# Moving a state addition on VectorE directly behind the scans that feed it

**Profiler page.** How to read it: one execution, slowest core, us unless ns; L and a number is a source line. 1 busy time by engine, 2 the same in 40 slices (tenths; PEclk the granted TensorE clock), 3 DMA queues, 4 the chain that set the end, 5 groups by cost and what they waited for, 6 DMA issues and landing times.

```text
span 1021.7 us, 36074 instructions
## 1 busy us (share of the span) xinstructions
PE 946.5 (93%) x11828; PEld 761.6 (75%) x11828; DVE 793.2 (78%) x4906; ACT 535.9 (52%) x3058; POOL 385.6 (38%) x899
## 2 busy tenths in 40 slices
PE   1799999999999999999999999999999999999988
PEld 1676778777777777777778777777777777777666
DVE  3656677888888888888888888888888888776653
ACT  2633444555555555555555555555555555444343
POOL 7323232535353443435352535343343423221222
PEclk9999999999999999999999999999999999999999
DMA  7000000000000000000000000000000000000000
GB/s 222 4 2 4 2 5 3 5 3 3 7 3 7 3 7 3 7 3 8 3 7 2 6 4 2 7 3 7 3 8 3 4 3 5 2 5 2 4 2 6
DMA packets 11726, 9.93 MB, mean 10 GB/s; under 512 B 1970, under 2 KB 10516, under 8 KB 11540
## 3 DMA queue, kind: packets, MB, share of 16 engines
q1 hardware_dynamic: 11540, 7.63, 2.6%
HBM read 6.58 MB, written 1.05 MB: 7 GB/s over the span
## 4 chain that ended last, share of the span: by engine, by line
PE 68%; DVE 17%; issue 5%; POOL 5%; ACT 4%; POOLq 0%; DVEq 0%
PE gu L885 23%; PE dn L907 21%; PE zb L931 19%; DVE hist L773 8%; ACT feed L578 4%; DVE feed L797 3%; POOL rt_exps_a L429 2%; DVE hidden L750 2%; DVE w_lo L741 1%; PE zb L814 1%; DVE coef L640 1%; PE zb L823 1%; PE zb L820 1%; PE zb L844 1%; PE zb L817 1%
## 5 line engine op out<-in xcount | busy, mean ns | idle before, releaser
L578 ACT ACTIVATE feed<-zb 128x4 f32<-128x4 f32 x2048 | 288.8, 179 | 429.9 <-PE zb L931 425.3
L773 DVE TENSOR_TENSOR_SCAN hist<-coef,feed 128x23 f16<-128x23 f32 x2048 | 338.5, 203 | 134.5 <-ACT feed L578 103.8
L885 PE MATMUL gu<-xs,w_hi 128*128 128x256 f16 (+3 forms) x2160 | 425.8, 267 | 5.3 <-DVE w_lo L741 4.0
L907 PE MATMUL dn<-wd,hidden 128*128 128x128 f32 (+1 forms) x2028 | 419.6, 295 | 7.6 <-DVE hidden L750 4.8
L931 PEld LDWEIGHTS zb<-hist,wh_hi 128*128 128x128 f16 x4096 | 263.7, 96 | 185.8 <-DVE hist L773 156.4
L931 PE MATMUL zb<-hist,wh_hi 128*128 128x2 f16 x4096 | 342.9, 169 | 35.8 <-DVE hist L773 27.3
L907 PEld LDWEIGHTS dn<-wd,hidden 128*128 128x128 f32 (+1 forms) x2028 | 299.3, 190 | 18.9 <-DVE hidden L750 6.3
L885 PE MATMUL gu<-xs,w_lo 128*128 128x256 f16 (+3 forms) x1080 | 285.2, 267 | 0.0
L931 PE MATMUL zb<-hist,wh_lo 128*128 128x2 f16 x2048 | 272.2, 164 | 0.0
L750 DVE SCALAR_TENSOR_TENSOR hidden<-gu,silu 128x128 f32<-128x128 f32 (+1 forms) x864 | 235.9, 274 | 27.3 <-ACT silu L589 26.6
L797 DVE TENSOR_TENSOR feed<-hist 128x16 f32<-128x16 f16 x1104 | 212.0, 192 | 40.5 <-DVE hist L773 1.6
(11 more groups left out here) (125 smaller groups left out, 587.9 us busy)
## 6 DMA issues: line engine op xcount, KB each, us to landing
w<-expert_gate SPq DMA_DIRECT2D x4, 352.0 KB, 6.1
w<-expert_up SPq DMA_DIRECT2D x4, 352.0 KB, 6.5
x<-x SPq DMA_DIRECT2D x32, 32.0 KB, 2.1
wd<-expert_down SPq DMA_DIRECT2D x4, 256.0 KB, 6.3
out<-acc_b SPq DMA_DIRECT2D x32, 32.0 KB, 1.8
wd<-expert_down SPq DMA_DIRECT2D x2, 192.0 KB, 7.3
wi<-w_in SPq DMA_DIRECT2D x1, 256.0 KB
w<-shared_gate SPq DMA_DIRECT2D x1, 176.0 KB, 2.4
```

The lines of the kernel that those rows point to most:

```text
L578: act.activation(c_slots, z.unsqueeze(2).to_broadcast([P, SEQS, 2]), ACT.Tanh, scale=1.0 / Z_SCALE).then_inc(c_ready[l], 1)
L773: dve.tensor_tensor_scan(out=hist[:, place(g, l):place(g, l) + STATE - 1], data0=at_step(coef[l][d % 2], t), data1=feed[g % 2][:, l].rearr ...
L885: mm = pe.matmul(dst, part[g][:, r], src[:, low, c], start=(g == 0 and p == 0), stop=(p == last), skip_group_check=True)
L907: mm = pe.matmul(dn[win.parity(w + e)][:, cols[h]], hidden[win.parity(w + j)][0:n, cols[h]], wd[0:n, j, :], start=(ch == 0 and h == first) ...
```

**Starting point.**

| | before |
|---|---|
| median of 3 runs | 1023.96 us (1023.78 to 1025.24) |
| the profiled execution: own time, span | 1023.82 us, 1021.7 us |
| TensorE matmuls (PE) busy | 946.5 us, 93% |
| VectorE (DVE) busy | 793.2 us, 78% |
| ScalarE (ACT) busy | 535.9 us, 52% |
| GpSimd (POOL) busy | 385.6 us, 38% |
| share of the chain that ended last | PE 68%, DVE 17%, issue 5%, POOL 5%, ACT 4% |
| scans (L773) | 2048, mean 203 ns |
| additions (L797) | 1104, mean 192 ns |
| multiplications into `hidden` (L750) | 864, mean 274 ns |

**Reference program.**

```python
x = x + 0.5 * ffn(layernorm(x))       # shared expert + 8 experts, top 2, width 352
x = x + rnn(layernorm(x))             # two layers, each with the loop below
x = x + 0.5 * ffn(layernorm(x))

def step(h, uv_t):                    # one token, both sequences; 1024 steps in order
    u_t, v_t = uv_t
    gate = sigmoid(u_t)
    cand = tanh(v_t + h @ W_h.T + b_h)
    h_new = gate * cand + (1.0 - gate) * h
    return (h_new, h_new @ W_out.T + b_out)
```

**Modification.** The addition and the waits on `h_ready` ahead of it move from the end of the half-step's work to directly behind the two scans. The multiplications, the norms, gates, the join and the input of the feed-forwards of the same half-step are issued behind it. The operations, their shapes and their semaphores are the same; the other engines' programs are the same.

```diff
@@ VectorE, window(), for k in range(HALVES) @@
                                 initial=0.0, op0=ALU.mult, op1=ALU.add).then_inc(h_ready[l], 1)
+                    if g is not None:
+                        for l in range(LAYERS):
+                            if layer_step(g, l):
+                                dve.wait_ge(h_ready[l], h_count(g, l) + 1)
+                        h_slots = feed[(g + 1) % 2][:, :, :, 0:SLOTS:SLOTS // COPIES]
+                        dve.tensor_tensor(h_slots, both_states(g, HI),
+                                          both_states(g, LO), ALU.add).then_inc(fed, 1)
                     for h in "ab":
                         for j, w, on in jobs_at(win, k, MULTIPLY[h]):
...
                     if win.active(2, TILES):
                         ffn_input(win, "a", k, BASE_FA, 2)
-                    if g is not None:
-                        for l in range(LAYERS):
-                            if layer_step(g, l):
-                                dve.wait_ge(h_ready[l], h_count(g, l) + 1)
-                        h_slots = feed[(g + 1) % 2][:, :, :, 0:SLOTS:SLOTS // COPIES]
-                        dve.tensor_tensor(h_slots, both_states(g, HI),
-                                          both_states(g, LO), ALU.add).then_inc(fed, 1)
```

**After the run.** The edit cost 7.4% of the run time.

The changed kernel takes 1100.09 us (1097.34 to 1103.72, 4 runs) against 1024.60 us before: a ratio of 1.0738, 95% interval 1.0697 to 1.078, so 75.5 us or 7.4% slower. The profiled execution took 1103.72 us, with a span of 1101.7 us. It was forecast slower, but at 1062 us, with 8 chances in 10 between 1034 and 1085.

A forecast was written before the change was run, and what follows sets the result against it. A recurrence of about 0.8 us a step bounds the kernel's middle, TensorE leading, VectorE nearly as full. About half of 85 us VectorE time, plus a few us, less slack: 1024 + 38 = 1062 us, 8 in 10 between 1034 and 1085.

The forecast's parts named there:

- What the change does to a step: VectorE, steps with work on both sides of the old addition: what followed it starts 0.18 us later.
- How many steps: Steps with VectorE work on both sides: 10 of 18 in one stretch, say 470 over the kernel, 85 us.
- Which share shows: Of 85 us of VectorE time about half, exposed where next scans follow at once and TensorE has little other work.
- Other steps: Elsewhere a few us, less a little slack; about 0.05 us lost per step with work only ahead of the addition.
- The way to the other side: Early addition spares next scans a wait, 0.1 us in some 100 steps, TensorE's queue hiding the bubble: about 1015 us.

**Why the prediction was off by half.**

**The main cause.** Moving the addition directly behind the scans that feed it puts a wait for the completion of VectorE's own last instruction where nothing covers it. With that wait alone moved, and the addition left in its place, the kernel took 1095.37 us against 1023.00 (7.1% slower); with the addition moved but reading the states of the step before, so that it has nothing to wait for (and computes other values), it took 1013.08 us. The changed kernel takes 1100.09 us. So the wait is nearly all of the loss: 72.4 us with the wait alone, 75.5 us in the changed kernel.

Late multiplications are not what carries it. In a kernel with the addition behind the multiplications, TensorE waited for them as little as before (4.9 us), and it was still 2.3% slower; with the multiplications last it waited for them as long as in the changed kernel, and the loss was 3.2% and not 7.4%.

**What the change does to a step: right, a little small.** I had said that the addition would start 0.10 us behind the end of the scans and that work behind it, in steps with work on both sides of the old addition, would come 0.18 us later: 0.10 us of gap, and 0.08 us because an independent operation starts before its predecessor's end. In the trace after, the median gap over all 1104 steps is 0.10 us, in steps with other work ahead as in bare ones, and the work behind the old addition starts 0.20 us later (median of the 475 steps). In the same step of both traces the next scans start 0.90 us behind the last ones instead of 0.74, so 0.16 us show. The Trainium skill, Perfetto Trace Analysis, section "DVE / Act Engine Instruction (TENSOR_ADD, Activation, etc)", says that the reported end of an operation is the acknowledged write, at which its semaphore is updated, and that the next instruction may begin to read its data ahead once its predecessor has finished computing. By that an independent operation can start ahead of the reported end and one that waits cannot; this case's trace agrees, with 0.08 us ahead and 0.10 us behind.

**How many steps: right.** I had taken 470 steps with other VectorE work both ahead of and behind the old addition, from 10 of 18 in one stretch; the trace has 475. They carry 67.3 of the 78.9 us by which the run of 1104 steps grew from one trace to the other.

**Which share shows: wrong.** This is the step that failed: 470 steps at 0.18 us are 85 us of VectorE time, and I had charged half of it, because the next scans had to follow at once and TensorE had to be short of other work. No row stood behind that half. In 376 of the 475 steps (79%) the next scans stood directly behind other VectorE work, and these lengthened by 0.156 us each, 58.8 us in all; the other 99 by 8.5 us. Of 0.18 us a step 0.142 us shows, 79% and not half. The recurrence runs scans, matmuls, tanh, scans, and TensorE's program is in order, so a late scan is passed on unless TensorE is still busy with what stands ahead of its recurrent matmuls. TensorE's 93% of busy time said that it mostly would be, and it misled. That time was not all work that has to be done: with the wait alone moved the same 11828 matmuls kept TensorE busy for 997.5 us instead of 946.5 us, with the granted clock at 0.994, and with the addition moved but without its wait for 947.5 us. So most of the delay (51 of 72 us) stands in the profile as busy time and not as idle. The better guide stood in the kernel before: ahead of the scans only 417 idle times ended on the tanh in 1104 steps, and in 430 the scans started within 0.05 us of the VectorE work ahead of them (601 in the changed kernel).

**Other steps: undersized.** I had added a few us for them and taken off a little for slack, which left 38 us in all. They grew by 11.6 us (628 steps). The loss of 0.05 us that I had for steps with work only ahead of the addition did not come: 213 steps grew by 0.6 us together, as the wait behind the old addition is traded for one of the same length ahead of the new. The rest falls on steps whose order of VectorE work did not change at all. Two things reach into those. One is TensorE's granted clock, which was lower in parts of the run, told below: of the 11.6 us 4.7 stand in 19 steps that touch such a stretch. What the other is worth stays open. TensorE's down matmuls waited 25.9 us for the multiplications instead of 4.8 us. With the addition in its old place and the multiplications last that wait was 27.5 us and the kernel took 1055.16 us, which the completion wait does not explain alone (the steps that it should lengthen grew by 11.9 us).

**The way to the other side: open only without the wait.** I had named that an addition early in the step spares the next scans a wait behind it, for 1015 us if the gap cost nothing. With the wait left out, which the kernel can't do without and still compute the same, the new order did take 1013.08 us, 1% less than before. No run tells whether what I had named is what gained it. With the wait the same order takes 87 us more.

**Which work covered the wait.** With the addition behind the multiplications and ahead of the norms, gates and reciprocals, the kernel took 1046.91 us; the steps whose only cover had been that other work grew by 23 us. With the multiplications behind the addition and the other work ahead of it, it took 1055.16 us. Multiplications and the other work both served as cover between scans and addition; the changed kernel took it away everywhere.

**What to carry to other kernels.**

Here an instruction that reads what the same engine has just written cost more than its duration: put an independent one between the two, and do not move a consumer forward against its producer unless something is waiting for its result. Count a completion wait as the gap plus the overlap that is lost, here 0.10 + 0.08 us against an operation of 0.19 us, for every instance. When two engines alternate in a loop, a high busy share of one does not mean that delays of the other are hidden, and the busy time itself can grow with the delay (by 51 us here, for the same matmuls). Ask at each turn what ended the wait, and charge the full delay where the looping instruction stands directly behind other work.

**What the hardware showed that was not expected.**

A wait on the engine's own last instruction, with nothing to cover it, put off the instruction behind it by 0.18 us (median of the 689 steps with work ahead of the addition, with the wait alone moved). Rows of the kernel before had given that; how much of it shows in the time was not expected. The Trainium skill, VectorE: DVE Perf Modes, section "The DRAIN you can't avoid", tells of eight copies that took as long with a semaphore after each as with one after the last, so that the semaphore costs nothing extra. Here every scan updates its semaphore in both kernels, and what cost time was to wait for it directly behind the scans: 7.1% of the kernel with the wait alone moved. For a wait in this place the measurement decides.

The granted clock of TensorE fell in some stretches of the changed kernel. Before the longest its matmuls had been no less busy than over the whole span (92% against 91%). The execution in windows (us, then busy us and instructions of PE, PEld, DVE, ACT and POOL, the granted clock, DMA):

```profile
455.00:460.00 5.00, 4.90 (x66) 4.17 (x62) 3.67 (x23) 3.13 (x18) 0.91 (x2) 1.00 0.00 2
460.00:465.00 5.00, 4.40 (x50) 3.43 (x49) 3.84 (x23) 2.07 (x12) 1.14 (x2) 0.84 0.02 5
465.00:470.00 5.00, 5.00 (x49) 4.28 (x47) 3.29 (x21) 2.06 (x13) 1.74 (x4) 0.50 0.00 0
470.00:475.00 5.00, 5.00 (x50) 4.59 (x49) 3.45 (x21) 2.43 (x14) 0.91 (x2) 0.64 0.00 0
475.00:480.00 5.00, 4.69 (x57) 3.37 (x57) 3.96 (x27) 2.43 (x15) 1.20 (x2) 1.00 0.01 3
```

From 463.4 to 473.6 us it ran at the lower of its two levels, 1.2 GHz, after 8.4 us in which matmuls were busy for 7.70 us (92%). The mean clock differs between executions: two at a mean clock of 0.983 and 0.984 took 1103.72 and 1102.66 us, two at 0.993 and 0.994 took 1097.52 and 1097.34 us. So some 6 us of the 75.5 at the median are an estimate for the clock (5.8 us for each 0.01, and 0.01 below the 0.999 of before). With the wait alone moved the clock was 0.994 and the kernel still 7.1% slower: the dips come on top and are not the cause.
